# Three staging slots and half products at the start, and a branch turned round in the feed-forward

### What does this kernel compute?

```python
x = _layernorm(x + _L0_attn_ref(x, qkvw, qkvb, ow, ob))
x = _layernorm(x + _L0_xattn_ref(x, ctx_4096, wq, wk, wv, wo, ln_w))
x = _layernorm(x + _L0_ffn_ref(x, gate_wq, gate_scale, up_wq, up_scale, down_wq, down_scale))
# attention: qkv = x @ qkvw + qkvb; softmax(q k^T * scale) v; then @ ow + ob
# feed-forward: silu(x @ gate^T * gs) * (x @ up^T * us), then @ down^T * ds
```

### What was edited?

The stage has three slots. The key weights' first half is multiplied before the second half is there: `half_keys` runs chunks 0 and 1 of the products for keys 0 and 1, and `keys` adds chunks 2 and 3. The two halves of the query weights are split after the reads of keys 0 and 1, one after each; the value weights are split after the queries. The loads are issued in order of use, with context tiles between the weight halves, and the values' bias later. In the feed-forward the test is turned round: the program without low parts stands first, right behind the branch, and the one with low parts is the Else; what follows the branch on SyncE (the stores) and on VectorE (the last norm) is copied into both.

```diff
-    steps = [("inputs", 0), ("weights", 0, 0), ("inputs", 1), ("weights", 0, 1), ("weights", 1)]
+    steps = [("inputs", 0), ("weights", 0, 0), ("half_keys", 0), ("half_keys", 1), ("inputs", 1), ("weights", 0, 1)]
...
-    steps += [("keys", 0), ("keys", 1), ("ctx_weights",)] + [("split", n) for n in range(SPLIT_AHEAD)]
-    steps += [("keys", 2), ("keys", 3), ("queries", 0), ("weights", 2)] + [("queries", m) for m in range(1, CH)]
+    steps += [("keys", 0), ("weights", 1, 0), ("keys", 1), ("weights", 1, 1), ("keys", 2), ("keys", 3), ("ctx_weights",)]
+    steps += [("split", n) for n in range(SPLIT_AHEAD)]
+    steps += [("queries", m) for m in range(CH)] + [("weights", 2)]
...
             def load_half(n, src):
-                if n >= 2:
-                    sp.wait_ge(w_split, n - 1)
-                sp.dma_start(stage[:, n % 2, :]..., src).then_inc(w_in[n % 2], 16)
+                if n >= WS:
+                    sp.wait_ge(w_split, n - WS + 1)
+                sp.dma_start(stage[:, n % WS, :]..., src).then_inc(w_in[n % WS], 16)
...
+            load_half(2, pieces[1][:, 0:2, :])
+            load_ctx(0)
+            load_half(3, pieces[1][:, 2:4, :])
+            load_ctx(1)
+            load_half(CTX_HALF, wkvT)
+            load_ctx(2)
+            load_ctx(3)
+            load_weights(2)
             sp.dma_start(bv_b[:, :], bv.partition_broadcast(SEQ)).then_inc(const_in, 16)
-            for n in range(CH):
-                load_ctx(n)
-            load_weights(1)
-            load_half(CTX_HALF, wkvT)
...
+            def half_keys(m):
+                assert ring.before(("keys", m)) == 0
+                pe.wait_ge(w_split, 1)
+                some_features(ps_x[:, ring.bank(("keys", m)), 0:TOK], m, 0, slice(0, TOK), range(CH // 2))
...
                 elif step == "keys":
-                    features(s, 0)
+                    features(s, 0, chunks=range(CH // 2, CH) if ("half_keys", at[0]) in schedule else range(CH))
...
-            with pe.If(some_low(pe)):
+            with pe.If(none_low(pe)):
+                tiles(False)
+            with pe.Else():
                 tiles(True)
-            with pe.Else():
-                tiles(False)
...
+            with dve.If(none_low(dve)):
+                tiles(False)
+                ends()
+            with dve.Else():
                 tiles(True)
-            with dve.Else():
-                tiles(False)
...
+            with sp.If(none_low(sp)):
+                for n in range(STAGES, len(WEIGHTS)):
+                    load_weights(n)
+                send_all()
```

More of the change, by code:

```diff
@@ L65, with triple @@
 QST_DMAS = 2 * TERMS + TERMS
-def triple(nc, out, lhs, rhs):
+def triple(nc, out, lhs, rhs, first=True, end=True):
     last = None
     for n, ((ah, al), (bh, bl)) in enumerate(zip(lhs, rhs)):
-        nc.tensor.matmul(out, ah, bh, start=n == 0, stop=False)
+        nc.tensor.matmul(out, ah, bh, start=first and n == 0, stop=False)
         nc.tensor.matmul(out, ah, bl, start=False, stop=False)
-        last = nc.tensor.matmul(out, al, bh, start=False, stop=n == len(lhs) - 1)
+        last = nc.tensor.matmul(out, al, bh, start=False, stop=end and n == len(lhs) - 1)
     return last
@@ L298, in encode @@
     QUAD = (0, 2, 1, 3)
+    WS = 3
     CX = SPLIT_AHEAD + 1
@@ L359, in encode @@
         ps_o = ps_s[:, :, 4 * SEQ:5 * SEQ]
-        w_in = [sem(f"w_in{i}") for i in range(2)]
+        w_in = [sem(f"w_in{i}") for i in range(WS)]
         w_high = sem("w_high")
@@ L459, in load_half @@
             def load_half(n, src):
-                if n >= 2:
-                    sp.wait_ge(w_split, n - 1)
-                sp.dma_start(stage[:, n % 2, :].rearrange("p (c n) -> p c n", c=src.shape[1]), src).then_inc(w_in[n % 2], 16)
+                if n >= WS:
+                    sp.wait_ge(w_split, n - WS + 1)
+                sp.dma_start(stage[:, n % WS, :].rearrange("p (c n) -> p c n", c=src.shape[1]), src).then_inc(w_in[n % WS], 16)
             def load_weights(piece):
@@ L484, in _ @@
             sp.dma_start(mask[:, :], head_mask).then_inc(qk_const_in, 16)
+            load_half(2, pieces[1][:, 0:2, :])
[6 more added lines that the diff above has]
+            load_weights(2)
             sp.dma_start(bv_b[:, :], bv.partition_broadcast(SEQ)).then_inc(const_in, 16)
-            for n in range(CH):
-                load_ctx(n)
-            load_weights(1)
-            load_half(CTX_HALF, wkvT)
+            load_x(0)
             sp.dma_start(bout_b[:, :], bout.partition_broadcast(SEQ)).then_inc(const_in, 16)
             sp.dma_start(lnw_b[:, :], lnw.partition_broadcast(SEQ)).then_inc(const_in, 16)
-            load_x(0)
             load_x(1)
@@ L495, in _ @@
             for step, *at in schedule:
-                if step == "weights" and at[0] + 1 < len(pieces) and at[0] > 0:
+                if step == "weights" and 1 < at[0] < len(pieces) - 1:
                     load_weights(at[0] + 1)
@@ L548, in use, with some_features, features @@
                 return ps_x[:, i, :], x_full[i]
-            def some_features(out, m, slot, tokens):
+            def some_features(out, m, slot, tokens, chunks):
                 at = slice(m * P, (m + 1) * P)
-                return triple(nc, out, [(w_h[:, slot, c, at], w_l[:, slot, c, at]) for c in range(CH)],
-                              [(xT_h[:, c, tokens], xT_l[:, c, tokens]) for c in range(CH)])
-            def features(step, slot, tokens=slice(0, TOK)):
+                return triple(nc, out, [(w_h[:, slot, c, at], w_l[:, slot, c, at]) for c in chunks],
+                              [(xT_h[:, c, tokens], xT_l[:, c, tokens]) for c in chunks], first=0 in chunks, end=CH - 1 in chunks)
+            def features(step, slot, tokens=slice(0, TOK), chunks=range(CH)):
                 out, full = use(step)
-                some_features(out[:, tokens], step[1], slot, tokens).then_inc(full, 1)
+                some_features(out[:, tokens], step[1], slot, tokens, chunks).then_inc(full, 1)
+            def half_keys(m):
+                assert ring.before(("keys", m)) == 0
+                pe.wait_ge(w_split, 1)
+                some_features(ps_x[:, ring.bank(("keys", m)), 0:TOK], m, 0, slice(0, TOK), range(CH // 2))
             def hidden(step, left, slot):
@@ L655, in _ @@
                     pe.wait_ge(in_split, at[0] + 1)
+                elif step == "half_keys":
+                    half_keys(*at)
                 elif step == "keys":
-                    features(s, 0)
+                    features(s, 0, chunks=range(CH // 2, CH) if ("half_keys", at[0]) in schedule else range(CH))
                 elif step == "queries":
@@ L709, in weights @@
                     n = half_of(piece, h)
-                    act.wait_ge(w_in[n % 2], 16 * (n // 2 + 1))
-                    nc.scalar.copy(w_h[:, slot, 2 * h:2 * h + 2, :], stage[:, n % 2, :].rearrange("p (c n) -> p c n", c=2)).then_inc(w_high, 1)
+                    act.wait_ge(w_in[n % WS], 16 * (n // WS + 1))
+                    nc.scalar.copy(w_h[:, slot, 2 * h:2 * h + 2, :], stage[:, n % WS, :].rearrange("p (c n) -> p c n", c=2)).then_inc(w_high, 1)
             def turn(step):
@@ L728, in _ @@
                 elif step == "ctx_weights":
-                    act.wait_ge(w_in[CTX_HALF % 2], 16 * (CTX_HALF // 2 + 1))
-                    nc.scalar.copy(wkv_h[:, :, :], stage[:, CTX_HALF % 2, :].rearrange("p (c n) -> p c n", c=CH)).then_inc(w_high, 1)
+                    act.wait_ge(w_in[CTX_HALF % WS], 16 * (CTX_HALF // WS + 1))
+                    nc.scalar.copy(wkv_h[:, :, :], stage[:, CTX_HALF % WS, :].rearrange("p (c n) -> p c n", c=CH)).then_inc(w_high, 1)
                 elif step == "split" and not on_pool(at[0]):
@@ L800, in weights @@
                     dve.wait_ge(w_high, n + 1)
-                    nc.vector.tensor_tensor(w_l[:, slot, 2 * h:2 * h + 2, :], stage[:, n % 2, :].rearrange("p (c n) -> p c n", c=2),
+                    nc.vector.tensor_tensor(w_l[:, slot, 2 * h:2 * h + 2, :], stage[:, n % WS, :].rearrange("p (c n) -> p c n", c=2),
                                             w_h[:, slot, 2 * h:2 * h + 2, :].bitcast(F32), ALU.subtract).then_inc(w_split, 1)
@@ L849, in _ @@
                     dve.wait_ge(w_high, CTX_HALF + 1)
-                    nc.vector.tensor_tensor(wkv_l[:, :, :], stage[:, CTX_HALF % 2, :].rearrange("p (c n) -> p c n", c=CH),
+                    nc.vector.tensor_tensor(wkv_l[:, :, :], stage[:, CTX_HALF % WS, :].rearrange("p (c n) -> p c n", c=CH),
                                             wkv_h[:, :, :].bitcast(F32), ALU.subtract).then_inc(w_split, 1)
@@ L1685, in feed_forward, with none_low @@
         sources = dict(zip(KINDS, (gate_in, up_in, down_in)))
-        def some_low(engine):
-            return engine.value_load(low_flag[0:1, 0:1], min_val=0, max_val=1) == 1
+        def none_low(engine):
+            return engine.value_load(low_flag[0:1, 0:1], min_val=0, max_val=1) == 0
```

(40 more changed lines are left out.)

### What does the profiler show before the change?

The page is one execution under the profiler, slowest core; times in us unless marked ns, Lnnn a source line. Parts: engine busy times, 40 slices in busy tenths (PEclk is TensorE's granted clock), DMA queues, the critical chain, the costliest instruction groups (busy, mean ns, idle before and its releaser), DMA issues. The chain is left out here.

```text
span 592.8 us, 8695 instructions; the slowest of 8 cores (584.8 to 592.8 us)
## 1 busy us (share of the span) xinstructions
PE 516.6 (87%) x3161; PEld 352.7 (59%) x3161; DVE 334.6 (56%) x596; ACT 289.7 (49%) x467; POOL 147.1 (25%) x178
## 2 busy tenths in 40 slices
PE   1669989698898885999999999999999997399993
PEld 1667766576666654655555555655556433388892
DVE  2354345553266772897777878877777201243346
ACT  3220464524445210358776777757786882042222
POOL 1140576866657425220001000010100000000003
PEclk9899999979998996999999999999999997699997
DMA  8681264583664426955448181836411100342201
GB/s 180 146 232 53 85 193 129 154 148 103 139 178 121 79 55 144 102 129 96 88 85 135 46 142 56 127 82 107 101 48 51 51 1 1 89 135 60 55 0 55
DMA packets 35080, 59.01 MB, mean 100 GB/s; under 512 B 9929, under 2 KB 20874, under 8 KB 35034
## 3 DMA queue, kind: packets, MB, share of 16 engines
q1 hardware_dynamic: 29418, 48.18, 37.5%
q10 hardware_dynamic: 5616, 10.23, 6.6%
HBM read 49.10 MB, written 9.19 MB: 98 GB/s over the span
## 5 line engine op out<-in xcount | busy, mean ns | idle before, releaser
L1409 ACT ACTIVATE c_prob<-c_ps_st 120x800 f32<-120x800 f32 (+1 forms) x192 | 156.6, 838 | 80.4 <-PE c_ps_st L1319 75.7
L1439 DVE TENSOR_REDUCE c_pmax<-c_ps_mx 128x1 f32<-128x480 f32 (+1 forms) x252 | 150.6, 650 | 33.1 <-PE c_ps_mx L120 32.7
L1333 PE MATMUL c_ps_pv<-c_prob,vaug 120*17 120x400 f32 (+1 forms) x768 | 83.2, 505 | 0.4 <-ACT c_prob L1409 0.4
L967 POOL TENSOR_TENSOR e_cx_l<-e_cx_f,e_cx_h 128x480 fp32r<-128x480 f32 (+1 forms) x48 | 60.7, 1274 | 43.5 <-ACT e_cx_h L738 42.4
L1319 PE MATMUL c_ps_st<-c_qst,kst 128*120 128x400 f32 (+1 forms) x144 | 40.8, 374 | 0.2
L1319 PE MATMUL c_ps_st<-qst,kst 128*120 128x400 f32 (+1 forms) x144 | 40.4, 362 | 0.0
L1319 PEld LDWEIGHTS c_ps_st<-c_qst,kst 128*120 128x120 f32 (+1 forms) x144 | 22.5, 182 | 26.5 <-issue 12.6
L120 PE MATMUL c_ps_mx<-kst,c_qst 96*128 96x480 f32 (+3 forms) x108 | 37.5, 399 | 0.1
L1562 POOL CAST gate_h<-c_stage 128x512 fp32r<-128x512 int32 x12 | 7.4, 616 | 118.4 <-DMA c_stage<-gate 118.4
L1319 PEld LDWEIGHTS c_ps_st<-qst,kst 128*120 128x120 f32 (+1 forms) x144 | 24.2, 182 | 18.0 <-issue 15.3
L72 PE MATMUL e_ps_x<-e_xT_h,e_w_h 128*128 128x400 f32 (+1 forms) x48 | 18.2, 380 | 18.9 <-DVE e_w_l L801 9.2
(11 more groups left out here) (225 smaller groups left out, 1071.2 us busy)
## 6 DMA issues: line engine op xcount, KB each, us to landing
e_cx_f<-ctxT SPq DMA_DIRECT2D x32, 240.0 KB, 3.8
kst<-kparts_scratch SPq DMA_DIRECT2D x36, 180.5 KB, 6.1
e_cx_f<-ctxT SPq DMA_DIRECT2D x16, 242.0 KB, 3.1
f_stage<-down SPq DMA_DIRECT2D x14, 256.0 KB, 2.7
c_stage<-gate ACTq DMA_DIRECT2D x13, 256.0 KB, 3.2
c_stage<-up ACTq DMA_DIRECT2D x13, 256.0 KB, 3.0
c_stage<-down ACTq DMA_DIRECT2D x13, 256.0 KB, 2.9
e_stage<-wqkv SPq DMA_DIRECT2D x6, 512.0 KB, 9.3
```

The lines of the kernel that those rows point to most:

```text
L967: nc.gpsimd.tensor_tensor(cx_l[:, n % CX, 0:w], cx_f[:, n % CF, 0:w], cx_h[:, n % CX, 0:w].bitcast(F32), ALU.subtract).then_inc(cx_split, 1)
L1333: done = nc.tensor.matmul(ps_pv[32 * c:32 * c + VW, 0:REP * SEQ], vaug[0:KTN[k], b, k, GROUPS * part + c, :], prob[0:KTN[k], s % 2, c, :], ...
L1409: nc.scalar.activation(prob[0:KTN[k], s % 2, 2 * pair:2 * pair + 2, :], ps_st[0:KTN[k], pair, :, 0:REP * SEQ], ACT.Exp).then_inc(exp_done[ ...
L1439: nc.vector.reduce_max(out, scores, AX.X).then_inc(mx_read, 1)
```

### How long did it take before?

| what | value |
|---|---|
| time, median of 3 runs | 594.57 us |
| the profiled execution's own time | 594.6 us |
| its span, slowest core (all cores 584.8 to 592.8) | 592.8 us |
| busy PE / VectorE / ScalarE / GpSimd | 87% / 56% / 49% / 25% |
| 13.9 to 36 us: PE busy, granted clock | 17.45 of 22.10 us, 0.92 |
| 36 to 60 us: PE busy, granted clock | 18.94 of 24.00 us, 0.93 |
| 250 to 486 us (attend): PE busy | 235.25 of 236.00 us |
| 514.2 to 572 us (feed-forward): PE busy | 57.80 of 57.80 us |

### What happened to the run time?

The edit saved 2.3% of the run time.

The changed kernel takes 580.11 us (median of 4 runs) beside 594.18 us for the kernel before, 14.1 us less; the ratio is 0.9767, with a 95% interval of 0.9747 to 0.9786. In its profiled execution, 580.18 us, the eight cores span 574.6 to 578.4 us; before, they spanned 584.8 to 592.8 us. Times are medians of all runs of a kernel; a few runs fell in a slower state, and the ratios, their intervals and the differences given with "some" go by the others.

What follows compares the result with a forecast made beforehand. TensorE, busy 87% of the span, was taken to bound the kernel. From 594.6 us, 9 for the start and 2.5 for the feed-forward entry came off and 1 for the jump was added: 584.1, called 584.0 us, range 578.5 to 590.0.

Steps and rivals of the forecast that it cites:

- the start: From kernel start to the stages after: start terms summed to 10 us, counted as 9 us gained.
- the entry to the feed-forward: Last low part to first feed-forward matmul, 5.5 us: falling into the program should remove about half, 2.5 us.
- Start, half products: First key products: two half products fit ahead of the second key-weight half, so keys 0 and 1 end 3 us sooner.
- Start, the hole at the key reads: TensorE's 4.6 us wait before the first key read: a read between query-weight splits and sooner weights gain about 4 us.
- Start, the hole at the query reads: 5.1 us hole from value-weight splits between query reads: moving them behind the queries gains about 2 us.
- Low clock: At the start: shorter TensorE holes mean less time at the low clock, about 1 us gained.
- One us taken off because bytes crowd together: At the start: 9 us counted instead of 10, since the same bytes crowd into a shorter start.
- The jump at the end: Kernel end: SyncE's new jump after the last store costs 1 us.
- The way to slower: Later stages paced by something immovable give back the start's gain, end jump costs 5.5 us: 600 us; slower chance 0.04.

### Why was the prediction right, and where its reasons were not?

The main cause of the gain is the order in which the weights are asked for. Before, 200 KB of bias and four context tiles of 242 KB stood ahead of the query weights, and the context weights, biases, rows of x and another context tile ahead of the value weights. On the slowest core the query weights were cast at 20.7 us and the value weights at 39.5, in the changed kernel at 12.2 and 22.5 (over all cores 18.6 to 20.7 and 31.3 to 39.5 before, 11.7 to 13.3 and 21.2 to 22.7 after), and the first scores start 11.7 us earlier. With the branch turned round throughout, four kernels show which part has the gain: old loads and old steps took 591.69 us, old loads and new steps 588.49, new loads and old steps 578.88, and both new 580.11. The loads are worth 8 us or more with either steps; the steps some 2 to 3 us with the old loads, which is within the noise, and nothing with the new ones. With the old order but three slots the changed kernel took 587.03 us, with the new order but two slots 580.07. Which of the moved loads counts most, the bias or the context tiles, was not tried. The Trainium skill, page "DMA: Bandwidth & Descriptors", section "Queues, rings and completion order", says that each DMA engine takes a ring's descriptors in order. The runs fit that: asked for at 10.05 us with neither ahead, the first half of the query weights was cast at 14.3 us; asked for at 9.20 us with the bias and tiles ahead, at 20.4. They do not tell the place in the queue from the mere number of bytes under way.

**The forecast time.** 584.0 us was forecast, 578.5 to 590.0; 580.11 came. The direction and range held, though faster by over 2% had been given only 0.38, less than the 0.58 for within 2%; the ratio's interval ends at 0.9786. The forecast was 3.9 us too high, through two terms that were sized too small: the start (9 taken, 11.7 measured at the first scores and 11.4 at the end of attend) and the entry to the feed-forward (2.5 taken, 4.1 measured). That the start came out within 3 us is in part luck: the 9 us were added up mostly from the order of the steps, and the order of the loads, which had the gain, stands in that sum with half a sentence.

**Start, half products, 3 us.** Multiplying the key weights' first half before the second half was there was to gain 3 us. The first product did begin 3.5 us earlier, but no gain of its own shows: without half products and with the other steps of before the scores start no later (37.26 beside 38.53 us on the latest core). What the half products win at the start is lost before the values: the value split now stands behind the last query read, and TensorE waits 3.0 us there; during the values that follow, matmuls then start 0.43 us apart (from 35.42 us on), where with the steps of before they stay 0.23 us apart.

**Start, the hole at the key reads, 4 us.** The prediction said that TensorE stood 4.6 us because VectorE did both query splits before the first key read; a read moved between them, with the weights "loaded sooner", was to win 4 us. Laying the wait to VectorE's order is the step that failed. The wait did shrink to 0.4 us, but with the splits in their old place and the weights early it was gone as well, and with the read moved and the weights late it was 5.6 us in all. The row of VectorE's split at 21.79 shows it idle for 8.04 us before, until ScalarE's cast; that cast began at 20.71, after 8.22 us of waiting for DMA. The earlier loads, named in passing, were the cause.

**Start, the hole at the query reads, 2 us.** The hole of 5.1 us was put down to the value-weight splits between the query reads. With the splits moved behind the queries 3.1 us of it were to remain before the values; 3.0 did. But it too was a wait for the landing: with the steps of before and the new loads there is no hole there at all. The move of the value split behind the queries, not tried by itself, shows no gain.

**Low clock, 1 us.** The same products took 26.59 us before and 24.74 after, 1.8 us less, with the granted clock at 0.91 and 0.94: right in kind and sized too small. Before, matmuls ran 0.33 us apart instead of 0.18 for about 3 us after each of the holes of 4.6 and 5.1 us; in the changed kernel such a stretch follows only the hole of 3.0 us, before the values.

**One us taken off because bytes crowd together.** No such loss shows: DMA moved the bytes at 241 instead of 181 GB/s in the stretch, the gain was larger than the 10 us of the sum, and the cores, which had drifted apart by 8.2 us at the first scores, came within 1.9 us. The time is that of the slowest core, and the late cores gained most: core 0 gained 4.5 us at the first scores (41.97 to 37.49), core 4 12.6 us (50.19 to 37.58).

**Entry to the feed-forward, 2.5 us.** On the slowest core the gap fell from 5.52 to 1.38 us, 4.1 us; over all cores of before it was 4.7 to 5.7, and it is 1.38 to 1.39 on each after. Half was too careful: the flag's load, the block's start and the branch all fit into what remains. With the branch turned round alone the kernel took 591.69 us beside 595.39. Transfers of instructions fall into this gap before (view of the DMA queues, 508 to 515 us, core 4: transfers, MB, share):

```profile
q8 instruction: 1, 0.02, 1.6%
q14 instruction: 1, 0.01, 0.4%
```

On each of the eight cores of before at least one falls into the gap; in the changed kernel none does on any core. The Trainium skill, page "Runtime: NRT & Kernel Launch", section "Instruction fetch mechanics", says that a taken branch to a target outside the window that was fetched ahead waits for a DMA of it. The traces agree with that reading, but they do not show which engine a transfer served, so it stays open whether TensorE waited for one. Shown is that the order of the two programs made the 4.1 us.

**The jump at the end, 1 us.** SyncE's jump after the last store was priced at 1 us, without a row behind the price. From the last norm on ScalarE to the end of the span it is 3.2 us before (core 4) and 4.0 after (core 2), 0.8 us more; over the cores 3.2 to 3.5 and 3.6 to 4.0. An instruction transfer now falls there, where before there was none (changed kernel, core 2, 574 to 579 us):

```profile
q14 instruction: 2, 0.02, 0.8%
```

**The way to slower.** It needed the later stages to be paced by something that does not move. They moved with TensorE: with the start changed and the branch of before the gain was some 10.5 us (583.82 us), with the branch turned round alone some 4.0, and with both 14.1.

### What carries over to other kernels?

When an engine waits for another engine's short instruction, follow the wait back until it ends at a DMA or at work; here a reorder of the engines' steps gained only some 2 us of 14 while the bytes came late. Early in a kernel, ask for transfers in the order in which they gate the first products, and put what is needed last behind them, even at the same number of slots. Where a branch chooses between two large programs, let the program that is nearly always taken stand right behind it; here that gained some 4 us.

### What did the runs show that was not expected?

A late landing can cost more than its delay. With the old load order and three slots, the first half of the query weights was cast at 16.30 us on core 6 and at 20.36 on core 7, 4.1 us apart; the first scores started at 38.66 and 46.10 us, 7.4 us apart. TensorE from 22 to 34 us on core 6, then on core 7 (columns as above):

```profile
22.00:34.00 12.00, 9.28 (x50) 8.68 (x48) 7.89 (x10) 3.10 (x4) 6.40 (x5) 1.00 0.69 234
```

```profile
22.00:34.00 12.00, 10.07 (x41) 10.04 (x42) 7.88 (x11) 5.69 (x7) 6.25 (x5) 0.72 0.91 282
```

Core 7 waited 5.7 us in all for key reads up to 23.93 us, core 6 only 1.1; after that hole core 7's next 16 matmuls start 0.33 us apart and its granted clock in the stretch is 0.72, where on core 6 they start 0.18 us apart at 1.00. So it does 41 matmuls where core 6 does 50. A delay can also cost nothing: with two slots and the new order the query weights were cast 2.2 us later than in the changed kernel (14.32 beside 12.17) and the value weights 3.1 us later (25.57 beside 22.50, slowest cores), and the first scores started only 0.2 us later.

The issue of a load does not always take SyncE the same time: in the kernel before four context tiles took it 5.29 us from 4.87 us on, in the changed kernel two took 0.91 us from 13.48 us on; why was not tried. What stands ahead of a load thus delays the asking as well as the landing: with the old order and three slots, where the first half of the query weights need not wait for a slot, it was asked for at 9.20 us, right behind four tiles that took SyncE 4.64 us, and at 3.71 us in the changed kernel.
